# Two attention layers: turned probabilities as plain float32 weights, recomputed for all of layer two

**Profiler page.** The page is one execution under the profiler, slowest core; times in us unless marked ns, Lnnn a source line. Parts: engine busy times, 40 slices in busy tenths (PEclk is TensorE's granted clock), DMA queues, the critical chain, the costliest instruction groups (busy, mean ns, idle before and its releaser), DMA issues.

```text
span 90.9 us, 1584 instructions; the slowest of 8 cores (86.9 to 90.9 us)
## 1 busy us (share of the span) xinstructions
PE 84.7 (93%) x522; PEld 73.6 (81%) x522; DVE 64.5 (71%) x137; ACT 58.2 (64%) x119; POOL 12.0 (13%) x33
## 2 busy tenths in 40 slices
PE   5974999999999999999999999799999999999980
PEld 5964779889899889999999887559668878878970
DVE  2044388699997799895893989967377988769500
ACT  5225053698845896786664744881789969788710
POOL 6000069600021000008100000000020400300000
PEclk9999999999999999999999999855699999999999
DMA  1882600000000000000000000000000000030011
GB/s 40 142 203 87 229 31 0 0 0 0 0 11 0 0 0 4 0 7 0 0 0 0 0 7 0 0 0 0 0 0 0 0 0 0 7 115 0 0 58 58
DMA packets 1878, 2.27 MB, mean 25 GB/s; under 512 B 464, under 2 KB 1488, under 8 KB 1872
## 3 DMA queue, kind: packets, MB, share of 16 engines
q1 hardware_dynamic: 1872, 2.19, 8.7%
HBM read 1.66 MB, written 0.52 MB: 24 GB/s over the span
## 4 chain that ended last, share of the span: by engine, by line
PE 83%; DMA 6%; DVE 3%; ACT 2%; SPq 1%; issue 1%; ACTq 0%
PE trans L406 11%; PE scores L490 6%; PE scores L304 6%; DMA x_raw<-x_tiles_dram 6%; PE scores L306 6%; PE scores L305 6%; PE trans L515 5%; PE accum L416 4%; PE accum L417 4%; PE accum L418 4%; PE accum L322 4%; PE accum L541 3%; PE accum L542 2%; PE accum L543 2%; PE misc L541 2%; PE misc L304 2%
## 5 line engine op out<-in xcount | busy, mean ns | idle before, releaser
L738 DVE TENSOR_TENSOR pt_lo<-trans,pt_hi 128x512 fp32r<-128x512 f32 x20 | 13.6, 684 | 3.6 <-ACT pt_hi L586 3.6
L586 ACT ACTIVATE pt_hi<-trans 128x512 fp32r<-128x512 f32 x20 | 11.6, 596 | 7.0 <-PE trans L406 6.9
L406 PE MATMUL trans<-ident,probs 128*128 128x128 f32 x80 | 12.2, 293 | 0.2 <-DVE v_lo L775 0.2
L779 DVE TENSOR_REDUCE neg_max<-scores 128x1 f32<-128x1024 f32 x8 | 9.8, 1221 | 2.5 <-PE scores L490 2.3
L406 PEld LDWEIGHTS trans<-ident,probs 128*128 128x128 f32 x80 | 10.0, 150 | 1.5 <-issue 0.8
L723 DVE TENSOR_REDUCE neg_max<-scores 128x1 f32<-128x1024 f32 x8 | 9.8, 1224 | 1.6 <-PE scores L306 1.3
L578 ACT ACTIVATE probs<-scores,exp_bias 128x1024 f32<-128x1024 f32 x8 | 8.9, 1118 | 1.8 <-DVE exp_bias L729 1.7
L416 PE MATMUL accum<-pt_hi,g_hi 128*128 128x256 f32 x32 | 9.7, 303 | 0.0
L791 DVE TENSOR_TENSOR pt_lo<-late_full,pt_hi 128x512 fp32r<-128x512 f32 x12 | 8.1, 687 | 1.5 <-ACT pt_hi L646 1.4
L418 PE MATMUL accum<-pt_hi,g_lo 128*128 128x256 f32 x32 | 9.0, 282 | 0.0
L417 PE MATMUL accum<-pt_lo,g_hi 128*128 128x256 f32 x32 | 9.0, 282 | 0.0
(11 more groups left out here) (214 smaller groups left out, 211.3 us busy)
## 6 DMA issues: line engine op xcount, KB each, us to landing
residual<-x_image_dram SPq DMA_DIRECT2D x1, 512.0 KB, 7.9
out_dram<-o_sb SPq DMA_DIRECT2D x4, 128.0 KB, 1.7
rest<-w_rest_dram SPq DMA_DIRECT2D x1, 401.5 KB, 6.4
x_raw<-x_tiles_dram SPq DMA_DIRECT2D x2, 128.0 KB, 2.9
x_raw<-x_tiles_dram SPq DMA_DIRECT2D x1, 256.0 KB, 5.3
head<-w_head_dram SPq DMA_DIRECT2D x1, 129.0 KB, 2.2
g_bias_rows<-g_bias_dram SPq DMA_DIRECT2D x1, 64.0 KB, 7.1
gate<-gates_dram SPq DMA_DIRECT2D x1, 1.0 KB, 6.7
```

The source lines that it names most:

```text
L406: last = nc.tensor.transpose(trans[:, bank, tile(n)], probs[:, k % 2, tile(4 * bank + n)], ident[:, :])
L586: nc.scalar.activation(pt_hi[:, p % 2, 4 * bank:4 * bank + 4, tile(i)], trans[:, bank, :].rearrange("p (n q) -> p n q", n=4), ACT.Copy).th ...
L738: nc.vector.tensor_tensor(pt_lo[at], trans[:, bank, :].rearrange("p (n q) -> p n q", n=4), f(pt_hi[at]), ALU.subtract).then_inc(pt_lo_read ...
```

**Old kernel.**

| what | value |
|---|---|
| time, median of 3 runs (lowest, highest) | 93.33 us (93.18, 93.5) |
| the profiled execution: span of the slowest core (4) | 90.9 us |
| spans of the 8 cores | 86.9 to 90.9 us |
| PE busy | 84.7 us (93%), 522 matmul instructions |
| weight loads busy | 73.6 us (81%) |
| VectorE busy | 64.5 us (71%), 137 instructions |
| ScalarE busy | 58.2 us (64%), 119 instructions |
| chain that ended last: PE | 83% |
| TensorE's waits: for theta's split, for the ones, for the weight's split | 1.4, 1.1, 0.5 us |
| first score matmul of layer one, of layer two | at 9.23 us, at 51.66 us |
| last matmul begins | at 87.99 us |

**Task.**

```python
theta, phi, g = conv(x, theta_w, theta_b), conv(x, phi_w, phi_b), conv(x, g_w, g_b)   # 1x1, 128 -> 128
attn = softmax(einsum('bcn,bcm->bnm', theta, phi), axis=-1)                           # 1024 x 1024
y = einsum('bnm,bcm->bnc', attn, g).reshape(B, C, H, W)      # rows of n refilled as an image
z = (1 - w) * x + w * conv(y, wz_w, wz_b)
q, k, v = conv(z, Wq, bq), conv(z, Wk, bk), conv(z, Wv, bv)  # q, k have 16 channels
att = softmax(einsum('bdi,bdj->bij', q, k) / sqrt(16), axis=-1)
out = gamma * einsum('bcj,bij->bci', v, att)
result = einsum('oc,bcn->bon', Wf, concat([out, z])) + bf
```

**Modification.** The turned probabilities are stored once, in plain float32, and are the weights of the product, with g or v (128 or 129 columns) as the moving operand. Theta, g, y, z, q and k's input, and v are no longer split; only x and theta are, for the scores of layer one, and q and k as before. In layer one the maximum instruction also copies the scores, negated, to SBUF, which frees their PSUM. In layer two all 1024 rows are made twice; the shift is the maximum alone (one row), the sum comes from a column of ones beside v, and the result is divided, turned back and added to the part of z in PSUM. The operands q and k are padded with zeros from 64 to 128 rows. x arrives in four blocks instead of three. The four order strings are new; no `stay` is in them.

```diff
-            def pv0(p, c):
...
-                for n in range(2 * c, 2 * c + 2):
-                    nc.tensor.matmul(result0, g_hi[:, tile(n)], pt_hi[:, p % 2, n, :], start=(n == 0), stop=False)
-                    nc.tensor.matmul(result0, g_hi[:, tile(n)], pt_lo[:, p % 2, n, :], start=False, stop=False)
-                    last = nc.tensor.matmul(result0, g_lo[:, tile(n)], pt_hi[:, p % 2, n, :], start=False, stop=(n == KT - 1))
-                last.then_inc(pv_done, 1)
+            def product(t, b):
+
+                dst = take_bank(("y", t), P) if b == 0 else group_bank(("y", t), P)
+                pe.wait_ge(g_full_ready, PAIRS)
+                pe.wait_ge(*copied(t, b))
+                for n in range(4 * b, 4 * b + 4):
+                    last = nc.tensor.matmul(dst, pt[:, t % 4 // 2, n, tile(t % 2)], g_full[:, tile(n)], start=(n == 0), stop=(n == KT - 1))
+                last.then_inc(pw_done, 1)
...
             def theta(p):
                 pe.wait_ge(a_ready, 1)
-                pe.wait_ge(x_lo_ready, x_parts_up_to((p + 1) * PAIR))
+                pe.wait_ge(x_loaded[p], 16)
                 if p >= 2:
                     pe.wait_ge(theta_ready, p - 1)
-                three(theta_bank(p), a_hi[:, :], a_lo[:, :], x_hi[:, pair(p)], x_lo[:, pair(p)]).then_inc(theta_made, 1)
+                nc.tensor.matmul(theta_bank(p), a_neg[:, :], x_raw[:, pair(p)], start=True, stop=True).then_inc(theta_made, 1)
...
             def s0(k, h):
 
                 if h == 0 and k >= 2:
-                    pe.wait_ge(probs_ready, k - 1)
+                    pe.wait_ge(max_ready, k - 1)
                 pe.wait_ge(theta_ready, k // 2 + 1)
-                pe.wait_ge(x_lo_ready, x_parts_up_to((h + 1) * HALF))
-                last = three(scores[:, k % 2, half(h)], theta_hi[:, tile(k)], theta_lo[:, tile(k)],
-                             x_hi[:, half(h)], x_lo[:, half(h)])
-                if h == 1:
+                if k < 2:
+                    pe.wait_ge(x_lo_ready, h + 1)
+                    at, ends = pair(h), h == PAIRS - 1
+                else:
+                    pe.wait_ge(x_lo_ready, 2 * (h + 1))
+                    at, ends = half(h), h == 1
+                last = three(scores[:, k % 2, at], theta_hi[:, tile(k)], theta_lo[:, tile(k)], x_hi[:, at], x_lo[:, at])
+                if ends:
                     last.then_inc(scores_ready, 1)
...
-                nc.vector.tensor_reduce(neg_max[:, k:k + 1], scores[:, k % 2, :], AX.X, ALU.max, negate=True).then_inc(max_ready, 1)
+                if k >= 2:
+                    dve.wait_ge(probs_ready, k - 1)
+                nc.vector.tensor_scalar(neg_scores[:, k % 2, :], scores[:, k % 2, :], u[:, k:k + 1], None, ALU.subtract, ALU.min,
+                                        accum_out=neg_max[:, k:k + 1]).then_inc(max_ready, 1)
...
+            def pv1(b, i, c):
+                if b == 0:
+                    pe.wait_ge(row_ready, i + 1)
+                    pe.wait_ge(ones_column, 1)
+                    pe.wait_ge(*v_ready(c))
+                elif c == 0:
+                    pe.wait_ge(o_ready, 2 * (b - 1) + i + 1)
+                pe.wait_ge(late_ready, chunk(b, c) + 1)
+                for n in range(2 * c, 2 * c + 2):
+                    last = nc.tensor.matmul(late_bank(i), pt[:, b % 2, n, tile(i)], v_ext[:, n, :], start=(n == 0), stop=(n == KT - 1))
+                last.then_inc(late_done, 1)
...
+            def o_turn(b, i):
+                pe.wait_ge(o_ready, 2 * b + i + 1)
+                last = nc.tensor.matmul(result_bank(b)[:, tile(i)], o_turned[:, tile(2 * b + i)], ident[:, :], start=False, stop=(i == 1))
+                if i == 1:
+                    last.then_inc(result_made, 1)
...
+            def late_out(b, i):
+                t = 2 * b + i
+                dve.wait_ge(late_done, 2 * chunk(b, 0) + CHUNKS * (i + 1))
+                nc.vector.reciprocal(late_inv[:, t:t + 1], late_bank(i)[:, ONES:ONES + 1]).then_inc(late_inv_ready, 1)
+                dve.wait_ge(late_inv_ready, t + 1)
+                nc.vector.tensor_scalar(o_turned[:, tile(t)], late_bank(i)[:, 0:P], late_inv[:, t:t + 1], None, ALU.mult).then_inc(o_ready, 1)
```

More of the change, by code:

```diff
@@ L100, in group_of, with build @@
         return "qk", LAST
-    if name in ("yT", "z") or name == "qk" and int(at[0]) < LAST:
-        return {"yT": "y"}.get(name, name), int(at[0])
+    if name == "z" or name == "qk" and int(at[0]) < LAST or name == "pw" and at[1] == "0":
+        return {"pw": "y"}.get(name, name), int(at[0])
     return None
 GROUPS = [group_of(step) for step in PE_ORDER.split(",") if group_of(step)]
-ACT_LATE, DVE_LATE = steps_of(ACT_ORDER, "lh"), steps_of(DVE_ORDER, "lh")
-def build(nc, x_tiles, x_image, w_head, w_rest, qk_bias, g_bias, gates, out):
+ACT_COPIES, DVE_COPIES = steps_of(ACT_ORDER, "cp"), steps_of(DVE_ORDER, "cp")
+ACT_Y, DVE_Y = steps_of(ACT_ORDER, "ye"), steps_of(DVE_ORDER, "ye")
+ACT_V, DVE_V = steps_of(ACT_ORDER, "vd"), steps_of(DVE_ORDER, "vd")
+DVE_STEPS = [step.strip() for step in DVE_ORDER.split(",")]
+def build(nc, x_blocks, x_image, w_head, w_g, w_rest, qk_bias, g_bias, gates, out):
     f32, f32r = mybir.dt.float32, mybir.dt.float32r
@@ L195, in build @@
[L195 to L200, removed]
@@ L224, in pair, with bank @@
             return slice(p * PAIR, (p + 1) * PAIR)
-        def x_part(c):
-            return slice(X_CUTS[c], X_CUTS[c + 1])
-        def x_parts_up_to(column):
-            return next(c for c, cut in enumerate(X_CUTS) if cut >= column)
+        def bank(name):
+            if name in ("A", "M"):
+                return {"A": accum, "M": misc}[name][:, :]
+            if name[0] == "T":
+                return trans[:, int(name[1]), :]
+            n = int(name[1])
+            return scores[:, n // 2, half(n % 2)]
@@ L239, in group_bank, with result_bank, at_of @@
+        def result_bank(b):
+            return bank("S0" if b % 2 == 0 else "S1")[:, 0:PAIR]
+        def at_of(group):
+            return GROUP_BANK.get(group, "M")
         def group_bank(group, columns=PAIR):
-            at = GROUP_BANK.get(group)
-            return misc[:, 0:columns] if at is None else scores[:, at[0], at[1] * HALF:at[1] * HALF + columns]
+            return bank(at_of(group))[:, 0:columns]
         def users(at):
-            return [group for group in GROUPS if GROUP_BANK.get(group) == at]
@@ L313, in warm @@
                                      start=True, stop=True)
-            def stay_warm(count, v_made_there):
-                if v_made_there:
-                    pe.wait_ge(v_ready, PAIRS)
-                else:
-                    pe.wait_ge(accum_drained, PAIRS)
-                for _ in range(count):
-                    nc.tensor.matmul(result0, warm_ones[:, :], warm_ones[:, :].unsqueeze(1).broadcast_to([P, 2, P]),
-                                     start=True, stop=True)
-            def free_bank(b):
-                if b == 1:
-                    pe.wait_ge(f_share_ready, 2)
-                elif b == 2:
-                    pe.wait_ge(scaled, 1)
-                else:
-                    pe.wait_ge(accum_drained, PAIRS + b - TURNED - 1)
             def scores_weight():
@@ new lines, in g @@
+            def g(p):
+                if p >= 2:
+                    pe.wait_ge(g_full_ready, p - 1)
+                    pe.wait_ge(u_ready, p - 1)
+                else:
+                    pe.wait_ge(wg_loaded, 16)
+                    pe.wait_ge(wu_ready, 1)
+                    pe.wait_ge(head_bias_ready, 2)
+                pe.wait_ge(x_loaded[p], 16)
+                for i in range(2):
+                    last = nc.tensor.matmul(g_bank(p)[:, i, 0:P + 1], x_raw[:, tile(2 * p + i)], wg[:, :], start=True, stop=True)
+                last.then_inc(g_made, 1)
@@ new lines, in s0 @@
+            def s0(k, h):
+                if h == 0 and k >= 2:
+                    pe.wait_ge(max_ready, k - 1)
+                pe.wait_ge(theta_ready, k // 2 + 1)
+                if k < 2:
+                    pe.wait_ge(x_lo_ready, h + 1)
+                    at, ends = pair(h), h == PAIRS - 1
+                else:
+                    pe.wait_ge(x_lo_ready, 2 * (h + 1))
+                    at, ends = half(h), h == 1
+                last = three(scores[:, k % 2, at], theta_hi[:, tile(k)], theta_lo[:, tile(k)], x_hi[:, at], x_lo[:, at])
+                if ends:
+                    last.then_inc(scores_ready, 1)
@@ new lines, in turn @@
+            def turn(k, b):
+                pe.wait_ge(probs_ready, k + 1)
+                if k == 0:
+                    pe.wait_ge(theta_ready, PAIRS - 1 + b)
+                    pe.wait_ge(ident_ready, 2)
+                else:
+                    pe.wait_ge(*copied(k - 1, b))
+                for n in range(4):
+                    last = nc.tensor.transpose(trans[:, b, tile(n)], probs[:, k % 2, tile(4 * b + n)], ident[:, :])
+                last.then_inc(trans_ready, 1)
+            def product(t, b):
```

(183 more changed lines are left out.)

452 lines of the change are left out of this document (166 added, 286 removed), and 47 rows, old and new, of tables (ACT_ORDER, DVE_ORDER, PE_ORDER).

**After the run.** New time over old: 0.894, so faster.

The changed kernel takes 82.95 us (82.42 to 83.39) against 93.37 us in the same comparison: ratio 0.894, 95% interval 0.886 to 0.902. That is 10.4 us, more than twice the 4.5 us forecast and outside the range.

What follows compares the result with a forecast made beforehand. The prediction took TensorE to bound the kernel where the change acts. It summed 93.3 - 1.0 (start and layer one) - 4.5 (layer two) + 1.0 (end) = 88.8 us, range 84.5 to 93.5.

Steps and rivals of the forecast that it cites:

- The step on layer two: Layer two, first score to last product: fillers go, products start sooner; 36.6 us becomes 26 plus 3 to 8, entered -4.5.
- The step on the start and layer one: Start and layer one: added TensorE work cancelled by lighter g and a first score matmul about 1.5 us earlier; entered -1.0.
- The price of the float32 products: Both sums over the probabilities: plain float32 products at 0.22 us each, 28.2 us instead of 22.5 us, +5.7 us.
- The eight output transposes: Added TensorE work: eight transposes of the output, +0.9 us.
- g and v: TensorE work on g and v: two thirds of their instructions gone, -2.5 us.
- The end: End of the kernel: gains a chain of reciprocal, scale, transpose and bias, +1 us.
- The way to the other side: Layer two: without fillers TensorE pauses on eight maxima, half-rate stretch lengthens by several us, 95.5 us; slower given 0.13.

**Why the prediction was wrong.**

**The direction was right, and the cause was not the one forecast.** The kernel gained 10.4 us, more than twice the 4.5 us forecast, and the largest part is the padding of q and k with zeros from 64 to 128 rows. Put into the kernel before by itself, it took 86.67 us where the kernel before took 92.69 us in the same comparison (ratio 0.9325, 0.928 to 0.937). Taken out of the changed kernel it made that one 100.2 us, slower than the one before the change. The prediction gave it no price at all: it mentions every added and removed matmul, and not the height of the operands.

**Why zero rows pay.** Two effects, each seen apart. First, TensorE loads the weights of the next matmul while the current one runs, but not across a change between 64 and 128 rows: a 64-row score matmul between full-height float32r neighbours put its two neighbours 0.63 us apart instead of 0.40, and between plain float32 products a round took 1.07 instead of 0.68 us. At a granted clock of 1.00, layer two (first score matmul to last product with v) took 33.4 us in the kernel before and 29.6 us with nothing changed but the padding. Second, the granted clock: in the profiled execution of the kernel before, seven of eight cores fell to 0.50, which is 1.2 GHz, in the passage between the layers and needed 36.2 to 36.4 us; the one that kept 2.4 GHz needed 33.4. With the padding none fell there. Nine full-height fillers in the passage, with ten more at the start, held it as well and took 89.69 us. Pauses are not what decides: the padded kernel kept the clock through a pause of 0.95 us, the unpadded one lost it after one of 0.34 us. How the chip weighs low matmuls or late loads in this is not settled.

**The step on layer two ("26 us of work with 3 to 8 us of losses: -4 us or so", entered in the sum as -4.5) was wrong in its cause.** It expected the gain from leaving out fillers and the full exponentials and from starting real products sooner. Measured it is 36.4 to 28.8 us, -7.6 us on the slowest core. The kernel before with padding still has all its fillers and exponentials, and takes 29.6 us for layer two. So once the rows are equal, the restructuring gives 0.8 us there, and the end behind it costs 1.4 us more: the two together bring nothing. Without the padding, at full clock, the new layer two takes 34.4 us, against 33.4 of the old.

**The step on the start and layer one ("-1.0") was mis-sized: on the slowest core layer two began 4.1 us earlier (51.59 to 47.48 us).** The prediction took one later start from the chain and did not look at the rate behind it. The first score matmuls of before were 0.43 us apart for 512 columns, the half rate, and this lasted until about 11 to 17.5 us depending on the core; 17.5 us was the slowest core. In the changed kernel the first ones have the full rate on all cores (0.12 us for 256 columns). It has 18 fillers (matmuls on ones whose results nobody reads) at the start where the old one has 15, and a pause of 0.75 us before the first scores (core 1) where the old one has 1.38 us (core 4); which of them kept the rate was not separated. Ten more fillers at the start, added to the padding, took the kernel before from a ratio of 0.9325 to 0.9131. From there to 0.894, about 2 us, is what all the rest of the change brings together. It lies in layer one and its start: with padding and fillers the old kernel reaches layer two at 49.0 to 50.2 us over the cores, the changed one at 47.0 to 47.6. How it divides among four blocks of x, fewer instructions for g, and scores copied out early was not taken apart.

**The price of the float32 products was right, two smaller terms were not.** Forecast 0.22 us each and 28.2 us for both layers; measured 0.89 us for four. The eight output transposes, forecast at 0.9 us, are plain float32 products in the code: 16 instructions 0.11 us apart, 1.8 us. And g and v fall from 48 instructions to 32, which is 1.8 us at 0.11 us each and not the 2.5 us forecast.

**The end was about right.** Forecast +1 us; from the beginning of the last product to the end of the span it was 2.9 us before (87.99 to 90.9) and 4.3 us after (76.31 to 80.6 on the slowest core), +1.4.

**The way to the other side was a real one.** The prediction gave 95.5 us if TensorE paused on the maxima without fillers and the half-rate stretch grew. The stretch does grow in the changed kernel without its padding, and by more: cores stay at 1.2 GHz for over 20 us, and it takes 100.2 us. Pauses did not bring it about, for on a core that fell (4) TensorE rested only 0.40 us in the 8 us before. The padding is what kept this from happening.

In sum, from before to after by ratios of separately timed kernels: padding 1 to 0.9325, full rate at the start to 0.9131, all the rest, turned float32 weights and recomputation included, to 0.894.

**What to carry to other kernels.**

- Look at the height of every matmul operand, not only at its columns. A low matmul (64 rows) alone among full ones (128 rows) pays for its weight load and for the next one's. Padding with zeros costs a memset, and nothing inside a run of equal height (two 512-column matmuls took 0.47 us at 64 rows and at 128).
- When a bundle of changes wins, put its least conspicuous part into the old kernel alone. Here one such part, the zero rows, carried most of the gain (a ratio of 0.9325 by itself, where the whole change reached 0.894), and everything but the padding and the rate at the start, the headline of the change included, about a fifth.
- Compare the cores of one execution: the one core that kept its clock gave the price of the clock for nothing.

**What the runs showed of the hardware.**

- A change between 64 and 128 rows stops the overlap of weight load and matmul: 0.23 us for one visit of a 64-row matmul among float32r matmuls, 0.39 us for one among plain float32 ones. The matmul itself is not slower. The Trainium skill, page "TensorE: Matmul & The Clock Gate", section "Why this matters for your kernels", says the same of 32 rows, that a single matmul takes as long as one of full height; the pairs at 64 rows here agree, 0.47 us both ways.
- A granted clock of 1.2 GHz can last over 20 us while TensorE never pauses (core 4 of the changed kernel without padding, 56 to 80 us), and it strikes a different set of cores in each execution of the same program.
- In the first microseconds the profile can give a clock of 1.00 while the matmuls are spaced for half of it (core 4 of the kernel before, 0.43 us for 512 columns up to about 17 us). On core 3, with the same spacing, it gives 0.50. Before the first change of the clock in a profile the spacing is to be trusted.
